# The first feed-forward layer of a four-layer block, from every expert for every token to blocks of routed rows

## The chip, the cores and the metric

One core of a Trainium2 chip runs the whole program. The metric is the device time of one execution in microseconds; three executions were timed and one was profiled. TensorE is the matmul engine, VectorE (DVE in the profile), ScalarE (ACT) and GpSimd (POOL) work on tiles in SBUF, SyncE (SP) issues most DMAs; indirect DMAs are issued by GpSimd.

## The reference, cut to what matters

`x` has 16 sequences of 256 tokens, 4096 tokens of 256 channels. Four layers follow one another, each on the layer-normalised `x` and added to `x`: a linear ("lightning") attention with decay, 16 heads of 16; a feed-forward layer with 32 experts of 96 hidden units; a causal attention with 16 query heads and 4 key heads of 128; a feed-forward layer with 16 experts of 176 units, the best 2 for each token, and a shared expert. The change is in the second of them:

```
logits = x @ gate_weight.T ; probs = softmax(logits)              # 32 experts
top_vals, top_idx = top_k(probs, 8)
renorm = top_vals / max(sum(top_vals), 1e-12)
num_keep = min(sum(cumsum(renorm) < 0.8) + 1, 8)                  # 1 to 8 of the 8
rw = top_vals * (arange(8) < num_keep) ; rw = rw / max(sum(rw), 1e-12)
combine = sum(one_hot(top_idx, 32) * rw, axis=1)                  # [tokens, 32], mostly zeros
for each expert e:   g, u = split(x @ gate_up[e].T)               # 96 and 96
                     out += (silu(g) * u) @ down[e].T * combine[:, e]
```

## The kernel before, in words

Tokens are in 32 tiles of 128, one token on each partition. fp32 products are made of three products of split numbers (`HALVES`: low by high, high by low, high by high, in fp32r), so each product in the text is three matmuls for each 128 rows of contraction. The program has stages one after another, each a block in which every engine runs its own list of instructions and waits on semaphores.

- `lightning_phase`, the first attention: 16 steps of two tiles. VectorE weighs the scores with the decay table (`weigh`, 16 operations of 384 columns a step), normalises the tile of the next step (`normalise`), adds the result (`add_result`) and takes the statistics of the tile after that. TensorE's order is written out in `step`. GpSimd adds the output bias and computes the inverse deviations. SP loads `x` two steps ahead (`load_behind`) and stores results, and sends ahead the weights of the next stage (`next_weights`, about 9 MB).
- `ffn_phase`, the first feed-forward layer, dense: 8 steps of four tiles. The 3072 hidden units of all experts are 24 chunks of 128. For each chunk TensorE makes gate and up for 512 tokens (12 matmuls of 512 columns) and the down product (12 of 256); VectorE multiplies by the unit's weight of the token (`by_unit`, zeros where the expert isn't chosen). The routing of the next step is spread over the chunks (`shift`, `probabilities`, `running_shares`, `keep_by_share`, `combine`). Beside it SP clears the buffer `rows_by_expert` of the last layer, 8 DMAs of 9472 KB (`clear`).
- `grouped_phase`, the second attention: 16 steps of two tiles; the routing of the last layer (`Routing`) goes along, and its rows are scattered by expert with indirect DMAs on GpSimd (`scatter`). SP loads `x` two steps ahead and, at the start, the stage's weights and those of the last layer.
- `run_experts`: the last tile's routing, a table of blocks (`make_table`), then 80 blocks of 128 rows, each of one expert, written out one after another. SP reads the block's first row from the table into a register (`value_load`), loads 128 rows (ring of 4 buffers) and stores the result of the block 8 before (`LAG`). TensorE in iteration i does `gate_up(i)`, `transpose_x(i + 2)`, `transpose_h(i - 1)`, `project_down(i - 2)`.
- `fetch_back`: each token's two results are fetched by indirect DMAs and added, beside the shared expert.

```
def store(b):
    sp.wait_ge(y_ready, b + 1)
    sp.dma_start(sorted_y[b * P:(b + 1) * P, :], y[:, b % RING]).then_inc(y_stored[b % RING], 16)
for b in range(BLOCKS):
    row = sp.value_load(table[0:1, b, 0:1], min_val=0, max_val=ROWS - P)
    if b >= RING:
        sp.wait_ge(tr_ready, b - RING + 1)
    sp.dma_start(xb[:, b % RING], sorted_x[bass.ds(row, P), :]).then_inc(loaded[b % RING], 16)
    if b >= LAG:
        store(b - LAG)
```

Of the kernel before, what the change touches and what calls it, by code (L numbers as in the profile page):

```python
# [4 lines left out]
F32 = mybir.dt.float32  # L5
F32R = mybir.dt.float32r
# [24 lines left out]
I32 = mybir.dt.int32  # L31
GU1 = 2 * I1
# [4 lines left out]
ZEROS = 2 * C  # L37

# [7 lines left out]
class Chain:  # L46
# [8 lines left out]

    def add(self, instruction):
        instruction.then_inc(self.sem, 1)
        self.n += 1
# [8 lines left out]
def move_x(sp, steps, tiles, src, dst, xin, results_at, loaded, result_ready, results, stored, behind=None, beside=None, one_more=True):  # L67

    def load(step, buf):  # L70
        sp.dma_start(xin[:, buf], src[:, bass.ds(step * tiles, tiles), :]).then_inc(loaded[buf], 16)

    def store(step, buf):
        sp.wait_ge(result_ready, results * (step + 1) + 1)
        sp.dma_start(dst[:, bass.ds(step * tiles, tiles), :], results_at[buf]).then_inc(stored, 16)

    sp.sem_inc(result_ready, 1)
    sp.sem_inc(stored, 16)
    load(0, 0)  # L80
    load(1, 1)
    if behind is not None:
        behind(sp)
    with sp.Fori(0, steps // 2 - 1) as i:
        for u in range(2):

            store(2 * i + u, u)
            load(2 * i + u + 2, u)
            if beside is not None:
                beside(sp, 2 * i + u + 2)  # L90
    store(steps - 2, 0)
    if one_more:
        load(0, 0)
    store(steps - 1, 1)
    sp.wait_ge(stored, 16 * (steps + 1))
    sp.wait_ge(loaded[0], 16 * (steps // 2 + (1 if one_more else 0)))

def ffn_phase(nc, tag, banks, w, weights_loaded, weights_value, down_loaded, src, dst,
              experts, hidden, routed, keep, behind, beside, beside_done):  # L100
# [4 lines left out]
    T = 4  # L105
    TOK = T * P
    STEPS = NT // T
    NCH = -(-hidden // P)
    WEIGHED = routed // P
    REP = P // experts  # L110

    STATS, NORM, TR0, TR1, LOGITS = 2, 5, 7, 9, 11
    SHIFT, EXPS, PROBS, SHARES, CHOOSE, COMB, COMB_T = 12, 13, 14, 15, 16, 17, 19
    COPY0, COPY1, COPY_COMB = 8, 10, 20

    with ExitStack() as ctx:
        def sb(name, shape, dt=F32):
            return ctx.enter_context(nc.sbuf_tensor(f"{tag}_{name}", shape, dt))
# [2485 lines left out]
```

## Time and profile before

| | us |
|---|---|
| median of 3 runs (2683.31 to 2694.3) | 2688.42 |
| the profiled execution | 2690.73 |
| its span, first to last instruction | 2689.1 |
| TensorE busy in the span | 2396.3 (89%) |
| VectorE busy | 1857.1 (69%) |
| ScalarE busy | 1236.0 (46%) |
| GpSimd busy | 309.3 (12%) |

Busy times are those of instructions on the engine; matmuls overlap in their pipeline, so TensorE's busy time is no measure of how full it is. From start to start of two matmuls in a row is the time that one costs.

### The profile page before, as it was taken

How to read it: one execution, taken by the hardware profiler on the slowest of the kernel's cores; microseconds unless marked ns; L12 is line 12 of the kernel's file. 1: busy time of each engine (PE TensorE's matmuls, PEld its weight loads, DVE VectorE, ACT ScalarE, POOL GpSimd, SP SyncE). 2: the span in 40 equal slices, each digit the busy share in tenths (PEclk: the TensorE clock that was granted, in tenths of full speed). 3: DMA queues.
4: the chain of work that ended last, by engine and by line, in shares of the span. 5: the costliest groups of instructions: out<-in, count | busy, mean ns of one | idle time of the engine just before them, and what ended most of it. 6: DMA issues, size and time to landing. Idle time of an engine off the chain costs nothing. (4 is left out here: it accounts for less than half of the span.)

```text
span 2689.1 us, 51961 instructions
## 1 busy us (share of the span) xinstructions
PE 2396.3 (89%) x16848; PEld 2116.9 (79%) x16848; DVE 1857.1 (69%) x4774; ACT 1236.0 (46%) x3455; POOL 309.3 (12%) x393
## 2 busy tenths in 40 slices
PE   6999499999999999977988988898888889659988
PEld 5777388888888888866887878787888788559977
DVE  5777656656656566547777777777777787586656
ACT  3222333333333333326666666666666666634422
POOL 3111200000000000000011111111101111140054
PEclk9999699999999999998999999999999999879989
DMA  5100613042240440013000000000000000233354
GB/s 196 35 32 24 256 58 147 15 162 78 84 162 2 160 159 5 17 60 138 9 21 22 21 22 21 22 21 22 21 22 21 22 21 17 54 105 116 120 178 145
DMA packets 90027, 188.77 MB, mean 70 GB/s; under 512 B 9403, under 2 KB 31291, under 8 KB 88891
## 3 DMA queue, kind: packets, MB, share of 16 engines
q1 hardware_dynamic: 82323, 164.30, 17.3%
q0 software_dynamic: 7424, 20.98, 2.3%
q8 instruction: 146, 2.39, 0.4%
q14 instruction: 134, 1.10, 0.1%
HBM read 67.81 MB, written 117.44 MB: 69 GB/s over the span
## 5 line engine op out<-in xcount | busy, mean ns | idle before, releaser
L358 ACT CAST f_h_high<-f_gated 128x256 fp32r<-128x256 f32 x384 | 142.9, 408 | 416.8 <-DVE f_gated L530 416.8
L513 DVE TENSOR_TENSOR f_gated<-f_silu,bank 128x512 f32<-128x512 f32 x193 | 132.8, 688 | 288.9 <-PE bank L265 246.6
L1599 ACT ACTIVATE ga_probs<-bank,ga_bias 128x128 f32<-128x128 f32 (+1 forms) x512 | 215.6, 435 | 232.8 <-DVE ga_bias L1738 232.4
L1461 PE MATMUL bank<-ga_kr,ga_q 128*128 128x128 f32 (+1 forms) x1024 | 211.5, 330 | 18.0 <-issue 12.9
L307 PE MATMUL bank<-down_low,f_h_high 128*128 128x256 f32 x768 | 218.7, 285 | 5.2 <-DVE f_h_low L536 5.2
L307 PE MATMUL bank<-f_down_high,f_h_low 128*128 128x256 f32 x768 | 216.1, 281 | 0.0
L307 PE MATMUL bank<-f_down_high,f_h_high 128*128 128x256 f32 x768 | 215.9, 281 | 0.0
L1607 ACT ACTIVATE ga_probs<-ga_probs,ga_rinv 128x128 f32<-128x128 f32 (+1 forms) x512 | 208.6, 469 | 0.0
L1362 DVE TENSOR_TENSOR ga_by_sin<-ga_raw,sin_q 64x512 f32<-64x512 f32 x256 | 175.7, 686 | 8.0
L345 ACT ACTIVATE f_silu<-bank 128x512 f32<-128x512 f32 x193 | 115.2, 597 | 138.3 <-PE bank L265 138.1
L1472 PE MATMUL bank<-ident,ga_probs 128*128 128x128 f32 x768 | 131.1, 280 | 44.9 <-ACT ga_probs L1607 44.7
L536 DVE TENSOR_TENSOR f_h_low<-f_gated,f_h_high 128x256 fp32r<-128x256 f32 x384 | 146.5, 423 | 26.4
L265 PE MATMUL bank<-f_hT_low,f_gate_high 128*128 128x512 f32 x386 | 155.5, 403 | 8.9 <-issue 4.5
L307 PEld LDWEIGHTS bank<-down_low,f_h_high 128*128 128x128 f32 x768 | 145.7, 190 | 15.0 <-DVE f_h_low L536 7.6
L1444 PE MATMUL bank<-ga_hT_low,ga_wq_high 128*128 128x256 f32 x512 | 155.9, 304 | 1.4 <-DVE wq_low L1707 1.4
L1484 PE MATMUL bank<-ga_probsT,ga_v 128*128 128x256 f32 x512 | 156.5, 388 | 0.0
L265 PE MATMUL bank<-f_hT_high,gate_low 128*128 128x512 f32 x386 | 156.4, 405 | 0.0
L265 PE MATMUL bank<-f_hT_high,up_low 128*128 128x512 f32 x386 | 154.0, 399 | 0.0
L953 DVE TENSOR_TENSOR la_weighted<-bank,la_decay 128x384 f32<-128x384 f32 x256 | 126.0, 550 | 40.1 <-PE bank L789 39.6
L530 DVE TENSOR_TENSOR f_gated<-f_gated,f_by_unit 128x256 f32<-128x256 f32 x384 | 146.1, 422 | 10.9 <-issue 4.4
L265 PE MATMUL bank<-f_hT_high,f_gate_high 128*128 128x512 f32 x386 | 153.0, 396 | 0.0
L1461 PEld LDWEIGHTS bank<-ga_kr,ga_q 128*128 128x128 f32 x1024 | 135.6, 193 | 21.8 <-issue 14.3
(338 smaller groups left out, 7336.1 us busy)
## 6 DMA issues: line engine op xcount, KB each, us to landing
rows_by_expert<-zeros SPq DMA_DIRECT2D x8, 9472.0 KB, 28.8
ex_xb<-rows_by_expert SPq DMA_DIRECT2D x80, 128.0 KB, 2.0
results_by_expert<-ex_y SPq DMA_DIRECT2D x80, 128.0 KB, 1.7
gu<-in_gu SPq DMA_DIRECT2D x1, 5632.0 KB, 25.1
f_xin<-x_after SPq DMA_DIRECT2D x9, 512.0 KB, 4.8
la_xin<-in_x SPq DMA_DIRECT2D x16, 256.0 KB, 2.7
x_after<-la_xout SPq DMA_DIRECT2D x16, 256.0 KB, 2.0
x_after<-f_rows SPq DMA_DIRECT2D x8, 512.0 KB, 3.2
```

Of the source, the lines that this page charges most:

```text
L265: last = nc.tensor.matmul(banks_of[r][0:m], wt[a][:, k, j * P:j * P + m], hT[c][:, b, k, :], start=((k, a, c) == products[0]), stop=((k, a ...
L307: last = nc.tensor.matmul(y_banks[k // 2][:, (k % 2) * C:(k % 2 + 1) * C], h[a][0:m, r, k * P:(k + 1) * P], down[c][0:m, j, :], start=(j = ...
L358: nc.scalar.copy(h[0][0:m, r, at], gated[0:m, r, at]).then_inc(high_h_ready, 1)
L513: nc.vector.tensor_tensor(gated[0:m, r], silu[0:m, r], up_banks[r][0:m], ALU.mult).then_inc(gated_ready, 1)
L530: nc.vector.tensor_tensor(gated[0:m, r, at], gated[0:m, r, at], by_unit[0:m, u, at], ALU.mult).then_inc(whole_ready, 1)
L536: nc.vector.tensor_tensor(h[1][0:m, r, at], gated[0:m, r, at], h[0][0:m, r, at], ALU.subtract).then_inc(h_ready, 1)
L1362: return eng.tensor_tensor(by_sin[to, r], raw[frm, r], w[f"sin_{side}"][frm].unsqueeze(1).to_broadcast([half, 2, TOK]), ALU.mult)
L1444: last = nc.tensor.matmul(bank[:, c * TOK:(c + 1) * TOK], wt[a][:, k, ch * HD:(ch + 1) * HD], hT[b][:, k, :], start=((k, a, b) == products ...
L1461: nc.tensor.matmul(s[:, c0:c0 + keys], qh[:, tile * P:(tile + 1) * P], kv[:, 0:keys], start=(tile == 0), stop=False, skip_group_check=True)
L1484: nc.tensor.matmul(out, v[:, 0, cols], probsT[:, hd % 2, 0:TOK], start=True, stop=False)
L1599: last = nc.scalar.activation(probs[:, r, c], s[:, c], ACT.Exp, bias=bias[:, r, tile:tile + 1], accum_out=rsum[:, r, tile:tile + 1])
L1607: last = nc.scalar.activation(probs[:, r, cols], probs[:, r, cols], ACT.Identity, scale=rinv[:, r, tile:tile + 1])
```

## The change

The dense stage is replaced, and its work is spread over three stages:

- In the first attention's steps a new class `FirstRouting` routes the tiles of the step before. VectorE gets `place` (of step t-2), `statistics`, `normalise`, `low`, `shift`, `divide`, `running_shares`, `keep_by_share` and `choose` (of step t-1); TensorE gets 4 transposes, 12 logits products and 4 products that count ranks; ScalarE two operations; GpSimd another inverse deviation and 16 indirect DMAs, each of which scatters 128 rows of 288 numbers (256 channels and the token's 32 weights) to the region of the expert that the token has in that place. Places that aren't kept go to spare rows.
- SP's clears of `rows_by_expert` move from the removed stage into the first attention's loop, two ahead of it and one for every two steps.
- A new stage `first_experts`: routing of the last tiles, tables, 32 DMAs that clear the 128 rows behind the end of each expert's rows, splitting of all experts' weights, then 288 blocks of 128 rows in the manner of `run_experts`. GpSimd picks each block's weight column; VectorE multiplies it in with the gate. The result copies alternate between VectorE and ScalarE.
- In the second attention `x` plus the eight results of each token are made by GpSimd: 16 indirect fetches a step, 14 of which add to what is in SBUF, in two sums that are joined by one add. A fetch that adds to a sum waits for the one before.
- The first attention's result stays in SBUF for its routing; the weights of the last layer's gate and up products are loaded at the start of `run_experts`, in four pieces, and no longer during the second attention.

```
+class FirstRouting:                                  # T = 2, rows of C + E0 = 288 numbers, K0 = 8
+    def scatter(self, pool, n, b, k, by_expert):
+        pool.wait_ge(self.idx_ready, n + 1)
+        for s in range(K0):
+            self.nc.gpsimd.indirect_dma_start(
+                out=by_expert[:, :], out_offset=bass.IndirectOffsetOnAxis(ap=self.idx[:, b, k, s:s + 1], axis=0),
+                in_=self.rows[:, b, k], in_offset=None).then_inc(self.scattered, 16)
...
+    def inverse_deviation(self, pool, n, reused=True):
+        if reused:
+            pool.wait_ge(self.scattered, 16 * K0 * self.T * (n - 1))
+        pool.wait_ge(self.var_ready, n + 1)
...
 def lightning_phase(...):                            # SP
             load_behind(0, 2, 0)
+            clear(sp, 0)
+            clear(sp, 1)
             with sp.Fori(0, (STEPS - 4) // 2) as i:
                 for u in range(2):
                     load_behind(2 * i + u + 1, 2 * i + u + 3, 1 - u)
                     store(2 * i + u, u)
+                clear(sp, i + 2)
...
             def step(t, u, loads, adds=True, look=True):          # GpSimd
                 add_bias(1 - u, loads)
+                routing.inverse_deviation(pool, t - 1, ...)
+                routing.scatter(pool, t - 2, u, 0, rows_by_expert)
                 if look:
                     inverse_deviation(t + 2)
+                routing.scatter(pool, t - 2, u, 1, rows_by_expert)
...
                 project_k(t + 1, 1)                               # TensorE
+                pe.wait_ge(k_ready[0], PAR * (t + 2))
+                routing.transposes(pe, t - 1, 1 - u, proj_banks[0])
                 outputs(t, u, 3)
+                pe.wait_ge(k_ready[1], PAR * (t + 2))
+                routing.logits(pe, t - 1, proj_banks[1])
                 project_v(t, 1 - u)
                 scores(t + 1, 1 - u, 0, 0)
                 scores(t + 1, 1 - u, 0, 1)
+                routing.ranks(pe, t - 1, proj_banks[0])
...
                     add_result(t - 1, 1 - u, filled(t, OUT))      # VectorE
+                routing.place(dve, t - 2, u, proj_banks[0])
+                routing.statistics(dve, t - 1, xout[:, 1 - u])
                 weigh(t, 1, range(2), first)
                 low_hT(t + 1)
                 weigh(t, 1, range(2, GROUPS), first)
+                routing.normalise(dve, t - 1, 1 - u, xout[:, 1 - u])
                 weigh(t, 2, range(GROUPS), first)
                 weigh(t, 3, range(GROUPS), first)
+                routing.low(dve, t - 1, proj_banks[0])
                 statistics(t + 2, u, loads)
                 low_of(oT[1], o_banks[u], oT[0]).then_inc(o_copied, 1)
+                routing.shift(dve, t - 1, proj_banks[1])
                 copy_v(t, 1 - u)
+                routing.divide(dve, t - 1)
+                routing.running_shares(dve)
+                routing.keep_by_share(dve)
+                routing.choose(dve, t - 1, 1 - u)
...
-            ffn_phase(nc, "f0", banks, ...)
+def first_experts(...):                               # RING, LAG = 4, 6
+        def load(b):
+            row = sp.value_load(table[0:1, 0, b:b + 1], min_val=0, max_val=E0 * REGION0)
+            if b >= RING:
+                sp.wait_ge(tr_ready, b - RING + 1)
+                sp.wait_ge(weight_ready, b - RING + 1)
+            sp.dma_start(xb[:, b % RING], rows_by_expert[bass.ds(row, P), :]).then_inc(loaded[b % RING], 16)
+        def store(b):
+            sp.wait_ge(y_ready[b % 2], b // 2 + 1)
+            sp.dma_start(results_by_expert[(b + 1) * P:(b + 2) * P, :], y[:, b % RING]).then_inc(y_stored[b % RING], 16)
+        sp.wait_ge(ends_ready, 1)
+        for e in range(E0):
+            row = sp.value_load(end_rows[0:1, e:e + 1], min_val=0, max_val=E0 * REGION0 - P)
+            sp.dma_start(rows_by_expert[bass.ds(row, P), :], zeros[:, 0:WIDTH]).then_inc(padded, 16)
+        sp.wait_ge(table_ready, 1)
+        sp.wait_ge(padded, 16 * E0)
+        sp.wait_ge(routing.scattered, 16 * K0 * NT)
+        for b in range(BLOCKS0):                      # 288
+            load(b)
+            if b >= LAG:
+                store(b - LAG)
...
+        for b in range(BLOCKS0):                      # GpSimd
+            e = pool.value_load(table[0:1, 1, b:b + 1], min_val=0, max_val=E0 - 1)
+            pool.wait_ge(loaded[b % RING], 16 * (b // RING + 1))
+            nc.gpsimd.tensor_copy(weight[:, b % WEIGHTS:b % WEIGHTS + 1], xb[:, b % RING, bass.ds(e + C, 1)]).then_inc(weight_ready, 1)
...
+        for i in range(BLOCKS0 + 2):                  # TensorE
+                experts[i] = pe.value_load(table[0:1, 1, i:i + 1], min_val=0, max_val=E0 - 1)
+                gate_up(i, experts[i])                # 6 matmuls of 192 columns
+                transpose_x(i + 2)                    # 2
+                transpose_h(i - 1)                    # 1
+                project_down(i - 2, experts.pop(i - 2))   # 3 of 256
...
+        for i in range(BLOCKS0 + 2):                  # VectorE; ScalarE: take_silu(i), copy_x(i + 2), copy_h(i - 1), copy_y odd
+                gate(i)
+                low_x(i + 2)
+                low_h(i - 1)
+            if i >= 2 and i % 2 == 0:
+                copy_y(i - 2)
+            if i >= RESULTS_AT and (i - RESULTS_AT) % 4 == 0 and (i - RESULTS_AT) // 4 < NT // EACH_PLACES:
+                find_results((i - RESULTS_AT) // 4)   # RESULTS_AT = 48
...
 def grouped_phase(...):                              # GpSimd
+            def gather(step, rounds):
+                for r in rounds:
+                    for half in range(2):
+                        for k in range(T):
+                            if r > 0:
+                                pool.wait_ge(gathered[half][k], 16 * (K0 // 2 * step + r))
+                            s = 2 * r + half
+                            op = {} if half == 1 and r == 0 else {"compute_op": ALU.add}
+                            nc.gpsimd.indirect_dma_start(
+                                out=sums[half][:, k], out_offset=None, in_=results_by_expert[:, :],
+                                in_offset=bass.IndirectOffsetOnAxis(ap=places_now[:, k, s:s + 1], axis=0),
+                                **op).then_inc(gathered[half][k], 16)
+            def step(t, u, fetch=True, look=True):
+                routing.inverse_deviation(pool, t - 1)
+                find(t + 2)
+                gather(t + 2, range(0, 2))
+                inverse_deviation(t + 1)
+                gather(t + 2, range(2, K0 // 2))
+                join(t + 2, u, t)
+                routing.scatter(pool, t - 1, sorted_x, rows_of)
```

## Rows read from the trace of the kernel before

**Rows 1.** Stages: us, busy time of each engine, clock, DMA share, GB/s.
```profile
0.00:292.00 292.00, 253.18 (x2880) 199.94 (x2880) 201.03 (x436) 76.64 (x149) 52.59 (x69) 0.98 0.19 68
...
292.00:1198.00 906.00, 863.12 (x4944) 755.11 (x4944) 553.48 (x1471) 312.45 (x640) 25.87 (x20) 0.96 0.26 97
...
1198.00:2333.00 1135.00, 986.70 (x7084) 892.37 (x7084) 866.62 (x2322) 717.29 (x2323) 130.91 (x217) 0.98 0.08 30
...
2364.00:2563.00 199.00, 176.56 (x1280) 170.75 (x1280) 139.29 (x350) 77.30 (x253) 24.10 (x12) 0.95 0.34 107
```
**Rows 2.** One step of the first attention, same view.
```profile
156.00:172.00 16.00, 15.04 (x180) 11.87 (x179) 11.65 (x28) 4.06 (x8) 2.21 (x3) 1.00 0.09 33
```
**Rows 3.** Timeline of VectorE, first attention: start, us, idle before it.
```profile
171.46 1.95 DVE L953 TENSOR_TENSOR la_weighted<-bank,la_decay 128x384 f32<-128x384 f32 x4 [1.61 <-PE bank L789]
```
**Rows 4.** Timeline of TensorE, logits of the dense stage.
```profile
814.96 0.26 PE L244 MATMUL bank<-f_router_high,f_hT_low 128*128 128x32 f32 x1
...
817.42 0.26 PE L244 MATMUL bank<-f_router_high,f_hT_high 128*128 128x32 f32 x1
```
**Rows 5.** Timeline of all engines, expert loop.
```profile
2479.72 0.28 PE L1979 MATMUL bank<-ex_down_high,ex_h_low 88*128 x1
...
2479.84 0.28 PE L1979 MATMUL bank<-ex_down_high,ex_h_high 88*128 x1
...
2480.31 0.41 DVE L2077 COPY ex_y<-bank 128x256 f32<-128x256 f32 x1
...
2480.75 0.33 SPq L1910 DMA_DIRECT2D results_by_expert<-ex_y  x1
...
2481.82 0.33 SPq L1919 DMA_DIRECT2D ex_xb<-rows_by_expert  x1
```
**Rows 6.** The block loads of the expert loop, by tile.
```profile
DMA to landing us min/median/max: 1.8/2.0/3.7
```
**Rows 7.** Timeline of GpSimd, scatters of the second attention.
```profile
1369.43 0.98 POOL L1224 DMA_INDIRECT rows_by_expert<-ro_rows,ro_idx  x1 [0.30 <-issue]
```
**Rows 8.** Waits of TensorE in the expert loop: total, times, longest.
```profile
PE bank L1968 <- DVE ex_gated L2066: 1.7, 1, 1.7
```
**Rows 9.** Timeline of VectorE, start of the expert stage.
```profile
2337.76 0.75 DVE L1076 BATCH_NORM_STATS2 ro_stats<-x_attended 128x6 f32<-128x256 f32 x2 [6.05 <-PEq L1258]
...
2353.19 0.17 DVE L2087 TENSOR_TENSOR ex_count<-ro_next_slot,first_slot 128x16 f32<-128x16 f32 x1
```
**Rows 10.** Timeline of VectorE, routing of the dense stage.
```profile
835.36 0.18 DVE L424 TENSOR_REDUCE f_tsum<-f_top 128x4 f32<-128x32 f32 x1
...
836.89 0.17 DVE L435 TENSOR_TENSOR f_cum<-f_cum 128x16 f32<-128x16 f32 x1
...
839.55 0.17 DVE L442 TENSOR_SCALAR f_active<-f_cum 128x28 f32<-128x28 f32 x1
...
840.60 0.18 DVE L452 RECIPROCAL f_rsum<-f_tsum 128x4 f32<-128x4 f32 x1
```
**Rows 11.** DMA issues: count, KB each, median us from issue to landing.
```profile
rows_by_expert<-zeros SPq DMA_DIRECT2D x8, 9472.0 KB, 28.8
...
router<-in_router SPq DMA_DIRECT2D x1, 32.0 KB, 18.1
...
rows_by_expert<-ro_rows,ro_idx POOLq DMA_INDIRECT x64, 2.4
...
fb_fetched<-results_by_expert,result_at POOLq DMA_INDIRECT x64, 3.0
```
**Rows 12.** Timeline of SP, start of the first attention.
```profile
35.68 1.75 SPq L661 DMA_DIRECT2D la_xin<-in_x  x2
...
65.74 0.35 SPq L671 DMA_DIRECT2D x_after<-la_xout  x1
```
**Rows 13.** Timeline of VectorE, start of the second attention.
```profile
1205.44 0.75 DVE L1679 BATCH_NORM_STATS2 ga_stats<-ga_xin 128x6 f32<-128x256 f32 x2 [11.21 <-DMA masked<-in_masked]
```
**Rows 14.** Two microseconds after those logits, view of rows 1.
```profile
820.00:822.00 2.00, 2.00 (x7) 1.56 (x6) 0.00 (x0) 0.00 (x0) 0.00 (x0) 0.53 0.00 0
```

More of the change, by code:

```diff
@@ L64, in done @@
         assert self.n == self.per, (self.n, self.per)
[L67 to L96, printed above, removed]
@@ L99, in ffn_phase, with __init__ @@
[L99 to L116, printed above, removed]
+class FirstRouting:
+    T = 2
+    WIDTH = C + E0
+    def __init__(self, nc, at, w, places):
+        self.nc, self.w, self.places = nc, w, places
+        T = self.T
@@ new lines, in round_router, with statistics @@
+    def round_router(self, act):
+        self.nc.scalar.copy(self.router[0][:], self.w["router"][:]).then_inc(self.router_high_ready, 1)
+    def statistics(self, dve, n, x):
+        nc, chain = self.nc, self.steps
+        chain.start(n)
+        for k in range(self.T):
+            chain.add(nc.vector.bn_stats(self.stats[:, k], x[:, k]))
+        chain.wait()
+        dve.sem_inc(self.apart, 1)
+        for k in range(self.T - 1):
+            chain.add(nc.vector.bn_aggr(self.mv[:, k], self.stats[:, k]))
+        nc.vector.bn_aggr(self.mv[:, self.T - 1], self.stats[:, self.T - 1]).then_inc(self.var_ready, 1)
@@ new lines, in divide @@
+    def divide(self, dve, n):
+        nc, chain = self.nc, self.steps
+        dve.wait_ge(self.exp_ready, n + 1)
+        chain.add(nc.vector.reduce_sum(self.tsum[:], self.expd[:], AX.X))
+        chain.wait()
+        chain.add(nc.vector.reciprocal(self.rsum[:], self.tsum[:]))
+        chain.wait()
+        chain.add(nc.vector.tensor_tensor(self.probs[:, :, 0:E0], self.expd[:], self.per_token(self.rsum[:], E0), ALU.mult))
+        chain.wait()
+        dve.sem_inc(self.apart, 1)
+        for k in range(self.T):
+            chain.add(nc.vector.max(self.top[:, k], self.probs[:, k, 0:E0]))
@@ new lines, in _ @@
+            for n in range(2):
+                find(n)
+                gather(n, range(K0 // 2))
+                join(n, n)
+                if n == 0:
+                    pool.wait_ge(weights_loaded, weights_value)
+                inverse_deviation(n)
+            find(2)
+            gather(2, range(K0 // 2))
+            join(2, 0, 0)
+            with pool.Fori(0, (STEPS - 4) // 2) as i:
+                step(2 * i + 1, 1)
+                step(2 * i + 2, 0)
+            step(STEPS - 3, 1)
```

1137 lines of the change are left out of this document (657 added, 480 removed).

## The prediction

> **What bounds the kernel now.** I read the stages first [rows 1]. The first feed-forward stage takes 906 us, a third of the span, and TensorE is busy in 863 of them: it is bound by TensorE, which multiplies every token with every expert. TensorE also leads the first attention, where one step of two tiles takes 16 us, 15.04 of them TensorE and 11.65 VectorE [rows 2]; VectorE's idle time there is waiting for TensorE, as the 1.61 us before the last set of scores shows [rows 3]. The second attention is left nearly whole by the change, and its steps have GpSimd idle for most of their time (131 busy of 1135 us). So the question is what the 906 us shrink to, and what is paid in the two stages around them.
>
> **What is removed.** The dense stage: 906 us.
>
> **The block loop.** In the expert loop there is already code of the same shape. Narrow matmuls go out 0.112 us apart ((817.42 - 814.96) / 22 steps) [rows 4], 256-column ones 0.12 us apart [rows 5]. A new block has 3 transposes and 6 gate/up products of 192 columns at 0.112, and 3 down products at 0.12: 1.37 us of TensorE. ScalarE and VectorE have some 0.8 and 1.0 us each, by the widths of the same rows. Neither is what I take as the bound. SP's loop is: the store goes out when the result is copied, the next load 1.07 us after the store (it reads the block's row from the table first), and a load 0.38 us ahead of the next store, so SP alone needs 1.45 us. And the new loop keeps a store only 6 blocks behind its load (8 in the old loop), so the load of block b+1 stands on SP behind the wait for the result of block b-6, and TensorE for that load two blocks later. By the times of one round [rows 5]: from the last down product (2479.84) to the store (2480.75) 0.91; to the next load 1.07; landing L; 0.1 for the semaphore. TensorE wants that load two blocks and 0.79 us after that same down product (the 0.12 of the product and 0.67 of gate/up). So two periods = L + 1.29. The old loop's load lands in 1.8, 2.0 (median) to 3.7 us [rows 6]. With L = 2.0 the period is 1.65; the new rows are an eighth longer, so I take L = 2.1 and **1.70 us**. 288 blocks: 490 us. Bounds: 1.45 (SP alone; 418 us) and 2.5 (L at its longest, 3.7; 720 us). Per block GpSimd also reads a table entry and copies one column. No row shows GpSimd reading a register; from the nearest, SP's 1.07 us for the same read and a DMA, and the 1.27 us between two scatters [rows 7], it fits inside 1.7 us; the lower bound is no cost.
>
> In blocks 48 to 76, eight pieces of the result table are inserted in VectorE's order, three passes over 1024 elements each. The old loop does one such piece, and TensorE waited 1.7 us for it [rows 8]; with less slack per block I take 2.5 us each: **20 us** (0 to 28).
>
> **The stage's start.** In the old expert stage VectorE starts 6.05 us late, and from its statistics to its first table operation 15.4 us pass [rows 9]. The new chain is longer by the two runs of small operations [rows 10] (1.71 and 1.23 us), so slots and expert ends are known some 25 us in. Then SP clears the end of each expert's region: 32 times a table read and a DMA, 1.07 us each [rows 5], 34 us; the last 16 scatters on GpSimd (16 x 1.27 = 20 [rows 7]) and the splitting of the weights on VectorE are covered by it. Then the landing and the first load, 5 us, and 3 us to fill the loop: **67 us** (55 if pads go out faster, 80 if splits slow down). The last stores add 5. The new stage: 67 + 490 + 20 + 5 = **582 us** for 906.
>
> **The first attention.** Per step VectorE gets 46 more operations. In the routing of the dense stage ten of the chain take 1.71 us with their waits, seven 1.23 [rows 10]: 0.173 each, so 41 small ones 7.1 us. Five are wide; by the 0.49 us (1.95 for four) of a 384-column one [rows 3] they are 2.3 us. That is 9.4, taken as 10 because some small ones are 64 wide. VectorE's occupied time becomes 11.65 + 10 = 21.7 of a step. Its idle time was 16 - 11.65 = 4.35; three new round trips come on top (rows to TensorE, ScalarE and back; logits to the shift; picks to ranks to slots), 1 us each by the 1.61 us wait [rows 3]: **29 us** a step. Lower bound 26, if the old waits cover the new. GpSimd has 16 scatters at 1.27 = 20.3 us a step, its old 2.21 us [rows 2], another deviation of 1.1 and waits for the scatters to land (2.4 [rows 11]): 26, just under. Behind its wait for the last scatters stand the deviations that VectorE's normalising waits for, so anything slower than 1.4 us a scatter lengthens the step. Fifteen steps grow by 13 us: **195 us** (150 to 255).
>
> The eight clears of 9472 KB move here, 28.8 us each [rows 11]. Two are put on SP's queue right behind the load of step 2, which goes out at 35.7 us [rows 12], ahead of the load of step 3. A 32 KB load behind 6 MB of weights took 18.1 us to land [rows 11], so loads on this queue wait for what stands before them: that load lands at about 36 + 58 + 3 = 97 us. Its statistics are wanted before the end of step 1, which is at 65.7 now [rows 12], about 69 with the added work: a stall of **28 us** (0 if the queue doesn't hold it back). The later clears go out every second step, with about 45 us until the next load is wanted: hidden.
>
> **The second attention and after.** A step needs 16 fetches, 20 us of GpSimd, of which each round of four (5.1 us to issue) waits for the one before; a plain fetch lands in 3.0 us [rows 11]. What an accumulating fetch takes, no row shows: from 3.0 up. GpSimd has more than 50 us free in each step of some 69 (1135 us over 16 steps and a start), and the fetch runs a step ahead, so up to 13 us each it costs nothing; I take 3 to 5. The start isn't covered: 16 fetches, a landing, the joining add, 28 us, less the 10 of the 11.21 us for which this start waits for weights now [rows 13]: **18 us** (10 to 60). In the expert stage the 5632 KB of gate/up weights are now loaded at its start instead of during the attention; first steps and the split of the down weights come later: **10 us** (0 to 20).
>
> **Sum**, against the profiled execution's 2690.7 us (span 2689.1; 2.3 us above the median of the runs): -906 + 582 + 195 + 28 + 18 + 10 = -73, which makes **2618**; I give 2620 us.
>
> **The clock.** After the narrow logits products, TensorE's granted clock stood at 0.53 for two microseconds while it was busy [rows 14], its lower level; in the step shown [rows 2] it is 1.00. In the new first attention TensorE waits some 5 us of each step for VectorE's chain and has 12 narrow products. At the lower level its 15.04 us are 28, with the 20 new matmuls 32, no longer beside VectorE but in turn with it: 33 us a step, 60 us more in the stage, 2680. By rows I put most of a step at full speed.
> The Trainium skill (TensorE: Matmul & The Clock Gate, "HAM oscillation — how this bites in real kernels") says that bursts of matmuls between waits can each begin cold, every time round; by it all fifteen steps would be the 33 us ones. No row of a loop like this one decides it.
>
> **Rivals.**
> (a) The forecast, 2560 to 2680: 0.50.
> (b) First attention at the lower clock, 2680, no change to speak of. For it: the idle tail in each step. Against it: the second attention keeps 1.00 with TensorE idle for a tenth of a step. 0.14.
> (c) Slower: the load's landing sets the blocks. At L = 3.7 the period is 2.5, 230 us more, 2850. It decides from L = 2.7 (period 1.99, +84 us). For it: the store ahead of each load and more traffic per microsecond than in the old loop [rows 6]. Against it: the median there is 2.0. 0.17.
> (d) Better: the old waits cover the routing (26 us), no stall, SP's 1.45 us a block: 2620 - 45 - 28 - 72 = 2475. For it: nothing but the stores' distance stands against 1.45. 0.14.
> (e) The sums by accumulating fetches don't come free: a fetch of 15 us makes GpSimd's step 75 us, 6 us over, and the start 60: about 2745. Nothing in the rows speaks for it but that it is unseen. 0.05.
>
> **Numbers.** About 0.5% (13 us) is what a measurement of this kernel tells from no change. Faster: (a) and (d), with a third of (b): 0.69; same: most of (b): 0.09; slower: (c), (e): 0.22. The range 2500 to 2770 leaves out the far parts of (c) and (d).
>
> **What would show it.** Right: first-attention steps of 29 us with VectorE over 70% busy; a hole before 100 us with the load of step 3 landing at about 97; 34 us of pad issues; blocks 1.7 us apart, with TensorE waiting for loads; second-attention steps unchanged. Wrong: blocks over 2 us, a clock of 0.5 in a whole stage, GpSimd without idle time in second-attention steps.

## The result and the profile after

The changed kernel takes 2745.45 us (median of 4, 2740.22 to 2747.62) against 2688.17 (2683.31 to 2694.3): a ratio of 1.0209, 95% interval 1.0183 to 1.0235. It is slower by 57 us where 70 us less were forecast; the time lies inside the range of 2500 to 2770, on the side of the slower rivals. The profiled execution's span is 2744.5 us, 55 more than before; by the working of the prediction it would have been 2616.

First the busy time of each engine by stretches of the changed kernel (columns as in [rows 1]): the first attention, the new stage's start, its blocks, the second attention's start, its steps, and the rest. The last two rows are pieces of the third.

```profile
0.00:524.00 524.00, 356.66 (x3180) 283.79 (x3180) 340.49 (x1160) 86.49 (x180) 285.39 (x323) 0.76 0.69 250
524.00:601.00 77.00, 10.01 (x36) 6.88 (x36) 41.81 (x84) 20.76 (x13) 48.52 (x39) 0.52 0.40 139
601.00:1200.00 599.00, 485.32 (x3441) 425.07 (x3439) 343.63 (x1038) 262.30 (x1004) 56.43 (x284) 0.95 0.44 134
1200.00:1248.00 48.00, 1.41 (x7) 0.85 (x7) 0.81 (x4) 0.72 (x3) 25.10 (x18) 0.54 0.68 189
1248.00:2276.00 1028.00, 892.57 (x6369) 805.32 (x6370) 792.14 (x2090) 644.66 (x2089) 540.81 (x468) 0.97 0.27 50
2276.00:2744.00 468.00, 391.25 (x2657) 358.77 (x2655) 309.76 (x779) 201.22 (x578) 113.43 (x106) 0.92 0.37 118
...
700.00:800.00 100.00, 76.59 (x419) 69.01 (x418) 65.66 (x154) 33.36 (x122) 9.65 (x36) 0.75 0.33 100
...
820.00:1120.00 300.00, 246.09 (x1837) 214.17 (x1835) 167.75 (x536) 138.91 (x536) 28.24 (x153) 1.00 0.47 144
```

To compare with the forecast I measure between the same instructions in both kernels: the last result of the first attention (289.01 before, 524.12 after), the first and last gating of a block (601.4 and 1199.5), the first and last statistics of the second attention (1205.44 and 2221.8 before; 1247.94 and 2276.0 after), the end.

| part | forecast | measured | off by |
|---|---|---|---|
| first attention grows | 223 | 235 | +12 |
| new stage, start to first block | 67 | 77 | +10 |
| blocks with result-table pieces | 510 | 598 | +88 |
| from the last block into the second attention (before: 12.5 from the last matmul) | 35 | 48 | +13 |
| second attention's steps grow | 0 | 12 | +12 |
| the rest grows | 10 | 1 | -9 |

(A few us of these are borders of stages that the table cuts otherwise than the prediction; together the parts make 126 of the 128 us between 2616 and 2744.5.) So the blocks carry two thirds of the miss. Two consecutive blocks on TensorE, its weight loads (PEld):

```profile
1000.88 0.28 PE L481 MATMUL bank<-fe_down_high,fe_h_high 96*128 x1
1001.54 0.19 PEld L464 LDWEIGHTS bank<-gu_low,rf_hT_high 128*128 128x128 f32 x1 [0.58 <-issue]
...
1002.91 0.28 PE L481 MATMUL bank<-fe_down_high,fe_h_high 96*128 x1
...
1003.47 0.19 PEld L464 LDWEIGHTS bank<-gu_low,rf_hT_high 128*128 128x128 f32 x1 [0.49 <-issue]
```

From gate/up to the end of the last down product the block takes 1002.91 + 0.12 - 1001.54 = 1.49 us, 0.12 more than priced. Then, ahead of every gate/up, TensorE does nothing for some 0.45 us (its weight loads pause for 0.49), and what ends that is "issue": its own queue, no other engine. Over 230 us of the loop, the waits, and behind them the count of one gate/up product (two a block, so 118.5 blocks, 1.94 us each):

```profile
PEld bank L464 <- issue: 63.0, 118, 0.8
```
```profile
L464 PE MATMUL bank<-gu_low,rf_hT_high 128*128 x237 | 74.1, 313 | 39.9 <-DVE fe_gated L574 25.1 <-DVE rf_hT_low L566 14.8
```

The second view puts the same gap down to VectorE's results, but in the loop's order the products wait for those of a block earlier, which were long there. What stands on TensorE's queue at that place is the read of the block's expert into a register (`pe.value_load`), which my working for a block left out. The timelines don't print register instructions, but the view of the read's own line (`--source L500`) does, over the same 230 us:

```profile
L500 PEldq TENSOR_LOAD <-fe_table x118: 296/306/549, 820.8 to 1048.8; - x118
L500 PEldq FUSED_REGOPS  x118: 151/151/151, 821.4 to 1049.2; - x118
L500 PEldq SEQ_ASSERT  x118: 18/18/18, 821.6 to 1049.4; - x118
```

The stall in the first attention is there: SP's timeline and VectorE's next statistics.

```profile
41.19 22.48 SPq L2729 DMA_DIRECT2D rows_by_expert<-zeros  x2
64.12 24.09 SPq L798 DMA_DIRECT2D la_xin<-in_x  x1
88.41 1.10 SPq L808 DMA_DIRECT2D x_after<-x_first  x1
...
97.90 0.75 DVE L1087 BATCH_NORM_STATS2 la_stats<-la_xin 128x6 f32<-128x256 f32 x2 [23.19 <-DMA la_xin<-in_x]
```

The load of step 3 lands at 97.9, forecast 97; [rows 12] have the first store at 65.74, now 88.41.

### The profile page after: what moved, and what is told of

The parts are those of the page before. It is cut to its first block and busy times, and to the rows that moved or that the text cites. A ratio compares the mean times of both kernels' runs of the same rounds, so it can differ in the third digit from the quotient of the medians.

```text
span 2744.5 us, 58262 instructions
## 1 busy us (share of the span) xinstructions
PE 2137.2 (78%) x15684; PEld 1880.7 (69%) x15684; DVE 1828.7 (67%) x5151; ACT 1216.2 (44%) x3865; POOL 1069.7 (39%) x1237
## 5 line engine op out<-in xcount | busy, mean ns | idle before, releaser
L320 POOL DMA_INDIRECT first_rows_by_expert<-rf_rows,rf_idx x256 | 264.9, 1035 | 79.9 <-issue 79.9
L464 PE MATMUL bank<-gu_low,rf_hT_high 128*128 x576 | 184.3, 320 | 90.0 <-DVE fe_gated L574 48.6
L1638 POOL DMA_INDIRECT ga_even_sum<-first_results_by_expert,ga_places_now x128 | 223.5, 1746 | 63.0 <-issue 37.2
L574 DVE SCALAR_TENSOR_TENSOR fe_gated<-fe_silu,fe_weight,bank 128x96 f32<-128x96 f32 x288 | 90.3, 313 | 235.2 <-ACT fe_silu L519 234.1
L464 PEld LDWEIGHTS bank<-gu_low,rf_hT_high 128*128 128x128 f32 x576 | 115.4, 200 | 143.2 <-issue 143.1
L1638 POOL DMA_INDIRECT ga_odd_sum<-first_results_by_expert,ga_places_now x128 | 193.9, 1515 | 39.0 <-issue 38.4
L464 PE MATMUL bank<-fe_gu_high,rf_hT_low 128*128 x576 | 165.5, 287 | 0.0
L464 PE MATMUL bank<-fe_gu_high,rf_hT_high 128*128 x576 | 164.4, 285 | 0.0
L1766 PE MATMUL bank<-wo_low,ga_attn_high 128*128 128x256 f32 x512 | 147.2, 288 | 2.8 <-DVE ga_attn_low L1972 1.8
L1714 PE MATMUL bank<-ga_hT_high,wq_low 128*128 128x256 f32 x512 | 149.2, 291 | 0.0
```

The costliest lines, as they stand in the source:

```text
L320: self.nc.gpsimd.indirect_dma_start(out=by_expert[:, :], out_offset=bass.IndirectOffsetOnAxis(ap=self.idx[:, b, k, s:s + 1], axis=0), in_= ...
L464: last = nc.tensor.matmul(gu_banks[b % 2][:, 0:GU0], hT[a][:, b % 2, k, :], gu[c][:, bass.ds(e, 1), k, :], start=((k, a, c) == products[0] ...
L1638: nc.gpsimd.indirect_dma_start(out=sums[half][:, k], out_offset=None, in_=results_by_expert[:, :], in_offset=bass.IndirectOffsetOnAxis(ap= ...
L1714: last = nc.tensor.matmul(bank[:, c * TOK:(c + 1) * TOK], wt[a][:, k, ch * HD:(ch + 1) * HD], hT[b][:, k, :], start=((k, a, b) == products ...
L1766: last = nc.tensor.matmul(bank[:, j * C:(j + 1) * C], attn[a][:, hd // 2 % HELD, at:at + P], wo[b][:, hd, :], start=((hd, a, b) == sums[0] ...
```

## The experiments

All edits are to the changed kernel unless said. R is the theory that TensorE's read sets the blocks; L is the prediction's, that the load behind the store does.

**One read, and the stores' distance.** Each alone:

```
-                experts[i] = pe.value_load(table[0:1, 1, i:i + 1], ...)      # e1: read once, ahead of the loop
+                experts[i] = only
-    RING, LAG = 4, 6                                                          # e2
+    RING, LAG = 4, 8
```

> In this kernel TensorE reads one expert number before the loop of the new stage, and every block multiplies with that expert's weights; all else stays. Theory R: TensorE sets the block's period of 1.97 us, with 1.37 us of its products and some 0.55 us in which its own queue reads the next block's expert from the table. Then the period falls to what comes next, SP's 1.45 us or the 1.70 us of the prediction: 288 blocks save 75 to 150 us, 2595 to 2670 us. Theory L, the prediction's: the load's landing, held back by the store 6 blocks behind, sets it; it landed later than thought. Then the period stays 1.97 us and the time 2745 us, within 10.

> The store follows its load by 8 blocks and not by 6, one number changed. Theory L: the wait of the load behind the store goes, the period falls from 1.97 us toward SP's 1.45 us, 70 to 150 us less, 2595 to 2675 us. Theory R: TensorE reads its register as before, the period stays 1.97 us, 2745 us within 10.

2686.57 and 2730.48 us, one execution each. One read: the same count over the same 230 us (128 blocks, 1.80 us), and a new wait.

```profile
L464 PE MATMUL bank<-gu_low,rf_hT_high 128*128 x256 | 68.1, 266 | 0.0
```
```profile
PEld bank L453 <- DMA fe_xb<-first_rows_by_expert: 50.5, 108, 1.3
```

The gap is gone, and TensorE waits for loads in 108 of 128 blocks: L is a real bound, 0.10 us above where I had put it, but it stood behind R. The longer distance leaves the steady blocks at 1.95 us. Of its 15 us some 10 are in the stage's blocks (588 us for 598); between 700 and 800 us 449 matmuls run in place of 419, which is 5 of them, perhaps because more blocks in flight carry the loop over VectorE's long pieces. Another 7 are in the first attention (455 us from its first result to its last, for 462), which this edit doesn't touch.

**Both gone.** The edits of e1 and e2 together.

> One read of TensorE before the loop (every block multiplies with the weights of the first block's expert), and the store 8 blocks behind its load. The read alone taken away left 1.80 us a block, with TensorE waiting for loads in nearly every block. Theory R: the reads and the prediction's load chain are two bounds, one behind the other; with both gone the blocks go down to SP's 1.45 us or to TensorE's 1.37: 288 x 0.35 = 100 us below the run with one read, 2580 to 2610 us. Rival: the loads' landing itself is the bound, not the store ahead of them; then it stays at 1.80 us and some 2680 us.

2644.49 us, one execution; 137 blocks in 230 us, 1.68 us each. Against e1 the stage's blocks take 505 us for 540; 10 us more of the gain are in the first attention, which the edit doesn't touch. SP's timeline:

```profile
1001.07 0.33 SPq L406 DMA_DIRECT2D fe_xb<-first_rows_by_expert  x1
1001.45 0.42 SPq L410 DMA_DIRECT2D first_results_by_expert<-fe_y  x1
1002.66 0.33 SPq L406 DMA_DIRECT2D fe_xb<-first_rows_by_expert  x1
```

SP is now nearly without a pause: 0.38 to the store, 1.21 to the next load, 1.60 us a block; 137 such rounds are 219 us, and its waits for results are another 10 of the 230. The forecast's lower bound for SP was 1.45. So three bounds stand close behind one another: 1.94 (TensorE with its read), 1.80 (load behind the store), 1.60 (SP); the first two were taken away by edits, the third is read from the trace alone.

**The read in another place.** The read of block i + 1 behind the gate/up products of block i, alone (e3) and with the distance of 8 (e4).

> TensorE reads the expert of the next block right behind the six gate/up products of this one, and no longer behind the three down products. Theory R: six products of 0.112 us (0.67 us) stand before the read in place of three of 0.12 (0.36 us), so at least 0.3 us of the gap of 0.46 to 0.7 us goes: 288 x 0.3 = 86 us less, 2650 to 2670 us, and 2610 to 2640 if the whole gap goes. Theory L: no change, 2745 us. A third possibility: the read waits until TensorE has finished what stands before it; then the gap only moves to behind the gate/up products and the time stays 2745 us, while the run with one read is faster.

> Both the early read and the store 8 blocks behind. Theory R with the prediction's chain as the bound behind it: with the read hidden, the early read alone stops at about 1.65 to 1.70 us a block, and the longer distance lets it go to 1.45: 2595 us against 2655 to 2670 for the early read alone. If the stores' distance was never a bound: the same as the early read alone, within 8 us.

2724.32 us (ratio 1.0123, 1.0095 to 1.0151) and 2719.73 (1.0099, 1.0068 to 1.0131). The gap moves to behind the six products and keeps most of its size; blocks take 1.93 and 1.90 us. In e4:

```profile
1002.85 0.19 PEld L464 LDWEIGHTS bank<-fe_gu_high,rf_hT_high 128*128 128x128 f32 x1
1003.39 0.20 PEld L453 LDWEIGHTS bank<-ident,fe_xb 128*128 128x128 f32 x2 [0.35 <-issue]
```

The third possibility of that expectation is nearest: little of the read is covered by products that stand ahead of it. The line of e4's read shows why: it starts when the fourth of the six products has begun to load its weights (1002.62 in the timeline), so that again only two or three of them are left to cover it.

```profile
L503 PEldq TENSOR_LOAD <-fe_table x1: 297/297/297, 1002.7 to 1002.7; - x1
```

**Four experts a read, and what a read consists of.** e6 fills four registers with one read, with LAG 8; e14 is the kernel with all four edits below, with the bounds checks of TensorE's reads left out; e15 is the changed kernel with its one read a block, LAG 6, and no checks.

```
+                if i % 4 == 0:
+                    _, some = nc.values_load_multi_w_load_instructions(table[0:1, 1, i:i + 4], engines=[PE],
+                                  min_val=0, max_val=E0 - 1)              # e14, e15: + skip_runtime_bounds_check_because=...
```

> TensorE reads the experts of four blocks by one instruction that fills four registers, and the store is 8 blocks behind; nothing is left out. Theory R, with a read's cost mostly one trip to the table whatever it brings: a quarter of 0.55 us a block is left, so the period is that of the run with one read and this distance plus 0.14 us: 1.6 us, 288 x (1.95 - 1.6) = 100 us below the run with only the longer distance, 2620 to 2645 us. If each number of a read is its own trip, nothing is won: 2720 us.

> The same kernel as the one with all four edits, with one difference: the eight bounds checks behind each read of four expert numbers on TensorE's queue are left out. Theory: the trip itself is most of the 1.44 us that a read of four holds TensorE; without the checks 1.2 us or more stay, 72 x 0.2 = 15 us less at most. Rival: the checks are half of it: 72 x 0.7 = 50 us less, down to SP's 1.60 us a block.

> The changed kernel, with one read a block, stores 6 blocks behind and no bounds checks on TensorE's reads. If the read is the cost: 1.9 us a block in place of 1.95, 2725 to 2745 us. If the two checks are half of the gap: 1.80 us a block, where the load's landing takes over, and 2690 to 2705 us, as with one read before the loop (2687).

e6: 2687.97 us (0.9989, 0.9971 to 1.0007). e15: 2720.05, one execution. e14: 2599.34 (0.9678, 0.9659 to 0.9698). The pauses ahead of gate/up over the same 230 us in e6, e14 and e15, in this order (us in total, times, longest; the last row is e15's wait for loads):

```profile
PEld bank L464 <- issue: 49.6, 33, 1.7
```
```profile
PEld bank L464 <- issue: 11.7, 34, 0.5
```
```profile
PEld bank L464 <- issue: 31.0, 115, 0.5
...
PEld bank L453 <- DMA fe_xb<-first_rows_by_expert: 16.0, 32, 1.5
```

By the pause of the weight loads: one number with its check 63.0 / 118 = 0.53 us. One number without: 31.0 / 115 = 0.27. Four with their checks: 49.6 / 33 = 1.50. Four without: 11.7 / 34 = 0.34. So the trip to the table leaves some 0.3 us uncovered whether it brings one number or four, and the check of each number adds 0.26 to 0.29. The reads' own lines agree: one load serves four numbers, but each number has its register operation and its assert (one read of the kernel with all four edits; then one of e14, which has neither):

```profile
L501 PEldq FUSED_REGOPS  x4: 146/148/151, 1004.6 to 1005.4; - x4
L501 PEldq SEQ_ASSERT  x4: 18/18/18, 1004.8 to 1005.6; - x4
L501 PEldq TENSOR_LOAD <-fe_table x1: 330/330/330, 1004.2 to 1004.2; - x1
```
```profile
L501 PEldq TENSOR_LOAD <-fe_table x1: 331/331/331, 1002.2 to 1002.2; - x1
```

My expectations for e6 (the trip is the cost) and for e14 were wrong, and the rival of e14 holds: 52 us. The changed kernel without checks (e15) stops at 1.85 us a block, where TensorE still pauses for the read and waits for some loads too; at 2720 it is above the 2690 to 2705 that I gave for checks of half the gap. e14 gets to 1.69, near SP's 1.60.

**The pieces of the result table.** e6 with 32 pieces of 256 elements a pass, one every 7 blocks, in place of 8 of 1024, one every 4 (`EACH_PLACES = 1`).

> The same, and the table of results is found in 32 pieces of 256 elements a pass, one every 7 blocks, in place of 8 pieces of 1024, one every 4. Theory: the eight pieces cost some 33 us because VectorE's three long passes outlast the slack of the blocks around them, and TensorE's clock falls in the waits (0.75 there); small pieces of some 1.2 us fit or cost 0.5 us each: 15 to 30 us less than the kernel with four reads. Rival: VectorE's order is as full with 32 small pieces, each with its own chain of waits: no change or up to 15 us more.

2668.10 us (0.9927, 0.9900 to 0.9953), 20 less than e6. The stretch from 700 to 800 us in e6 and then in e7:

```profile
700.00:800.00 100.00, 75.38 (x498) 70.56 (x496) 69.56 (x176) 39.63 (x147) 9.43 (x40) 0.83 0.39 116
```
```profile
700.00:800.00 100.00, 81.09 (x645) 76.53 (x644) 67.18 (x217) 49.74 (x189) 10.29 (x54) 0.97 0.50 150
```

645 matmuls for 498, and a granted clock of 0.97 for 0.83. But the pieces now go on to a later block, and between 820 and 1050 us there are 1460 matmuls for 1555: the blocks as a whole take 527 us for 541. Some 8 more of the 20 are in the second attention, whose steps take 1021 us together for 1029; all six kernels with small pieces have 1020 to 1024 there. Why is open.

**The clears.** The changed kernel with sixteen halves, each behind a step's store, none ahead of the load of step 3:

```
-            clear(sp, 0)
-            clear(sp, 1)
...
                     store(2 * i + u, u)
+                    clear(sp, i, u)          # 19 and 18 of the 37 parts
```

> The changed kernel with only its clears cut in halves, one behind the store of each step and none ahead of the load of step 3. Theory of the prediction: the stall of 23 to 28 us in the second step goes, 2720 us. If the clears' traffic also lengthens the steps that they stand in (29.7 us on average, 26.8 to 36), steps become even and shorter by another 10 to 20 us: 2700 to 2710. Rival: the load only waits in another place, for halves in each step, and GpSimd's scatters set the steps: 2735 to 2745.

2716.88 us (1.0118, 1.0089 to 1.0147): 28.6 less than the change. The first store goes out at 62.87 where it was 88.41:

```profile
62.87 0.36 SPq L808 DMA_DIRECT2D x_after<-x_first  x1
```

The second goes out at 87.75 for 109.40, so the stall was worth 22 us. Later steps take 28.8 us for 29.7. That may be no effect: among the ten kernels that have the changed kernel's first attention and its clears, the time from its first result to its last goes from 452 to 466 us.

**All four edits.**

> Four experts a read, stores 8 blocks behind, 32 small result pieces and the half clears together; nothing left out. If the causes are separate places of one line, the gains add: 2668 less the 28 us that the half clears gave the changed kernel, 2640 us, 1.8% below the kernel before. If the half clears' later traffic meets a block loop that is now faster: 2650 or more.

2651.32 us (0.9853, 0.9831 to 0.9876), 17 less than e7 and not 28. The first attention's last result does come 27 us earlier (494.9 for 522.2), but the blocks take 533 us for 527 and the second attention's steps 1024 for 1021; why, no run shows. With e14's edit this is the 2599.34 above, the fastest kernel of the study: 3.2% below the kernel before.

**What sets the first attention's steps.** On the kernel with all four edits. e10 moves the rank products behind the next step's output projection; e13 puts 20 products of 256 columns, read by nobody, ahead of them.

> The same, and in the first attention TensorE makes the output projection of the next step before the products that count ranks, so that its wait of some 4 us for VectorE's picks at the end of each step has work in it. Theory: that wait is on the path that sets the step (TensorE has 4.1 us idle there and then 2.7 us of projection at the lower clock before VectorE's next sets): 2 to 3 us a step, 30 to 40 us less than the kernel without it. Rival: VectorE's own chain sets the step, and TensorE would have waited later: within 8 us.

> The kernel with all four edits that beat the one before, and 20 more matmuls of 256 columns in each step of the first attention, which stand ahead of TensorE's wait for VectorE's picks and whose result nobody reads. Theory K: the lower clock that TensorE takes on after that wait lengthens the steps; with the wait filled the granted clock of the stage rises from 0.76 toward 0.9 and the steps shorten by 1.5 to 3 us: 20 to 45 us less, 2605 to 2630. Rival V: VectorE's and GpSimd's chain sets the steps whatever TensorE's clock is: within 8 us of 2651; and if the clock stays low, the extra matmuls take 4.3 us, longer than the wait, and it is slower by up to 15 us.

2657.44 us (0.9878, 0.9861 to 0.9894) and 2655.87 (0.9882, 0.9865 to 0.9899): 5 or 6 more, not less; the stage itself, from its first result to its last, takes 448 and 446 us for 436. The same 360 us of the stage in e9, e10 and e13:

```profile
120.00:480.00 360.00, 266.25 (x2432) 212.01 (x2436) 256.00 (x904) 55.61 (x119) 227.70 (x255) 0.76 0.72 262
```
```profile
120.00:480.00 360.00, 292.55 (x2368) 231.26 (x2364) 245.59 (x861) 56.19 (x120) 223.05 (x249) 0.72 0.71 256
```
```profile
120.00:480.00 360.00, 297.80 (x2588) 242.33 (x2588) 246.47 (x876) 55.75 (x120) 222.69 (x249) 0.82 0.70 254
```

In e13 the granted clock rose by 0.06, and VectorE got through fewer instructions (876 for 904). So neither edit helped, and what sets the step stays open. The clock isn't ruled out: e13's steps alternate between some 29 us at a granted clock of 0.88 and some 32 us at 0.74, with the same instructions in both, and the trace doesn't say which of the two brings the other.

```profile
174.80:204.10 29.30, 23.27 (x220) 19.20 (x221) 21.11 (x76) 4.68 (x10) 18.32 (x22) 0.88 0.74 266
204.10:236.50 32.40, 27.56 (x220) 22.39 (x220) 21.33 (x76) 4.68 (x10) 19.48 (x22) 0.74 0.66 239
```

**The new stage's start.** On the kernel with all four edits: half of the pads on ScalarE's queue, and 8 of the 32 scatters at the end of the first attention. The edit also has e10's move of the rank products in it, which the expectation doesn't say.

> As the first of these four, and the new stage's start is shortened at both of its long pieces: half of the 32 clears behind the experts' rows go out on ScalarE's queue, and 8 of the 32 scatters that stood in the new stage go out at the end of the first attention. Both pieces ended within 1 us of each other in the changed kernel (592 us). Theory: the pads (37 us from the moment that the ends are known) and GpSimd's scatters set the start together: 8 to 12 us less. Rival: something third (table, split weights) sets it: within 5 us.

2666.68 us (0.9914, 0.9898 to 0.9931), 15 more than the kernel with all four edits, and 9 more than e10. In the trace the stage's own part did get shorter, from its first statistics to the first block 62.2 us for 67.4; but the first attention's block now ends only when GpSimd has made the moved scatters, and from the last result to those statistics 19.9 us pass for 10.6. Together that is 4 us more and not 8 to 12 less. The rest of the 15 lies in the first attention, whose last result comes at 507.8 for 494.9, at a granted clock of 0.72 for 0.76 in the 360 us above; that goes with e10's edit, which alone has 510.6 and 0.72.

**Plain fetches.** The changed kernel with `op = {}` in place of `compute_op`, so that each sum holds only the last row.

> The changed kernel with plain fetches in place of accumulating ones in the second attention: each fetch overwrites, so the sums hold only the last place's row. Theory: an accumulating fetch holds GpSimd 0.5 us longer than a plain one (1.53 against 1.00 us), which matters only at the stage's start, where 16 stand on the path: 10 to 15 us less there, steps the same: 2730 us. If the accumulating fetches also stretch the steps (they grew from 67.8 to 68.5 us): another 10 us, 2720. Rival: the start waits for the fetches' landing and for the weights that load beside them, not for the kind of fetch: 2740 to 2745.

2765.24 us, one execution, above every figure that I gave. It can't be compared as a whole: the second attention's steps take 22 us more, and in 780 us of them the granted clock is 0.96 where the changed kernel has 0.99; whether the edit does that, one execution doesn't show. At the start of the stage a plain fetch holds GpSimd 0.95 us, an accumulating one 1.53, and the stage's first statistics come 43.4 us behind the last gating and not 48.4. So 5 us of that start are the kind of fetch; nothing was shown for the steps.

## Why the prediction was wrong

**The step that failed** is the first sum of the block loop: "1.37 us of TensorE". The expert's read on TensorE's own queue, with its bounds check, was in the diff and not in the sum. It adds some 0.45 us that nothing covers, and the products themselves take 0.12 more than priced; TensorE's period becomes 1.94 us, and TensorE, which I did not take as the bound, is it. Shown by taking the read away (1.80 us) and by taking the checks away (1.85), and the gap goes along when the read is moved (1.93). What misled me is [rows 5]: the old loop has the same read with the same check, and its gate/up products follow the last down product by 0.12 us. The trace of before shows what covers it there: the read starts at 2481.1, ahead of all six down products (the first loads its weights at 2481.26, the last at 2481.85), and the weights of the first gate/up product load at 2481.97, without a pause.

```profile
L1993 PEldq TENSOR_LOAD <-table x1: 295/295/295, 2481.1 to 2481.1; - x1
```
```profile
2481.85 0.19 PEld L1979 LDWEIGHTS bank<-ex_down_high,ex_h_high 88*128 88x128 f32 x1
2481.97 0.19 PEld L1959 LDWEIGHTS bank<-gu_low,ex_hT_high 128*128 128x128 f32 x1
```

In the new loop the same instructions take from 1002.6 to 1003.47, also 0.87 us, but only the three down products run beside them (the last loads its weights at 1002.79). So what covers a read is the work that TensorE still has when the read starts; no run changes the old loop to test that.

The Trainium skill (DMA: Bandwidth & Descriptors, "Latency and other measured facts") gives `tensor_load` a floor of some 600 ns. By that page 1.37 + 0.6 = 1.97 us, an estimate near the 1.94 measured, but by chance. The trace differs in the terms: the load itself takes 0.30 us, part of the read is covered, half of what stays open is the check, and the products take 1.49.

**The load behind the store** (1.70 us) was a bound, of 1.80, and hidden. Rival (c), slower by the blocks, came closest in its place and size (a period of 1.99, decided by the loads); its mechanism, a late landing, was not it: the loads land in 2.1 us at the median, as assumed. That rival (e) gives 2745, the time measured, is chance: it needs second-attention steps 6 us longer, and they grew by 0.8.

**The pieces** cost 32 us (419 matmuls in 100 us where the steady loop has 612) and not 20. At 4 us each in place of 2.5, the waits are longer than I took them for, and the granted clock is 0.75 there; what share of the 12 us is the clock's isn't shown.

**The start**: 37.2 us of pads as forecast (34), but the scatters were 32 and not 16, ended within a microsecond of the pads, and the border between the stages adds 10 us.

```profile
555.62 37.20 SPq L417 DMA_DIRECT2D first_rows_by_expert<-zeros  x32
...
591.38 0.96 POOL L320 DMA_INDIRECT first_rows_by_expert<-rf_rows,rf_idx  x1 [0.30 <-issue]
```

**The second attention's start**: an accumulating fetch holds GpSimd 1.53 us and 0.30 to the next, where I counted 1.27 for both; rounds also waited for landings, up to 4.0 us, beside the weights' loads.

```profile
1213.17 0.98 POOL L1638 DMA_INDIRECT ga_odd_sum<-first_results_by_expert,ga_places_now  x1 [0.31 <-issue]
...
1222.31 1.55 POOL L1638 DMA_INDIRECT ga_even_sum<-first_results_by_expert,ga_places_now  x1 [4.04 <-DMA ga_even_sum<-first_results_by_expert,ga_places_now]
1224.16 1.53 POOL L1638 DMA_INDIRECT ga_odd_sum<-first_results_by_expert,ga_places_now  x1 [0.30 <-issue]
```

The steps themselves have GpSimd free for half of their time (541 busy of 1028 us), so rival (e) is out. Of their 0.8 us a step about half goes with the pieces of the result table (e7); I can't say how.

**What was right**: the first attention. Steps of 29.7 us ((524.8 - 109.4) / 14 between stores of SP) for 29, the stall of 23 us for 28 in its place and from its cause. But the reasons are only partly shown, and some of it is luck: VectorE is 70% busy, as said, and TensorE stands at its lower clock for a good part of every step, which is rival (b)'s mechanism. One step:

```profile
456.00:458.00 2.00, 0.92 (x17) 0.68 (x10) 1.34 (x3) 1.11 (x3) 0.00 (x0) 1.00 0.19 74
...
460.00:462.00 2.00, 2.00 (x17) 1.65 (x19) 1.04 (x4) 0.00 (x0) 1.70 (x2) 0.50 0.19 74
...
464.00:466.00 2.00, 0.00 (x0) 0.00 (x0) 1.65 (x12) 0.00 (x0) 1.65 (x2) 0.50 0.38 145
...
470.00:472.00 2.00, 1.52 (x32) 0.93 (x28) 1.95 (x4) 0.00 (x0) 1.26 (x1) 1.00 0.52 203
```

The clock falls a microsecond behind the narrow logits products, stays low through the wait for the picks, and comes back some 10 us later. In other steps it falls only within that wait; behind the wait it stands at 0.50 for 3 us in all 15. The steps took 29.7 us on average all the same and not the 33 that I had worked out for a whole step at that level; the step from 166.2 to 196.9 takes 30.7 us at a granted clock of 0.72, the one behind it 27.9 at 0.87. The rule of the Trainium skill that I cited (TensorE: Matmul & The Clock Gate, "HAM oscillation — how this bites in real kernels") agrees with the trace in that TensorE comes out of this wait at the lower clock in every step.

## What to carry to other kernels

Price each engine's own queue, registers and checks included, before calling its products its cost: a read that one loop hides can stand open in the next, half a microsecond in each of 288 blocks here. Register instructions aren't in the timelines; the view of their source line shows them, in the trace of before too. When a loop has several bounds within a fifth of each other, removing the first buys only the distance to the second, so they have to be found one after another: here TensorE's read, the store ahead of the load, SP's table read. DMAs of megabytes ahead of a small load on the same queue can delay it by all of their time (here the load behind two of 9472 KB landed 57 us after the first of them went out), and smaller pieces behind the loads gave 22 us back.

## What the runs showed of the hardware

- A register read on TensorE's queue is a load of 0.30 us (0.33 for four numbers), and for each number a register operation of 0.15 and an assert of 0.02. In the new loop the load leaves 0.27 us of TensorE uncovered for one number and 0.34 for four, and the check of each number 0.26 to 0.29. Leaving the checks out gave 52 us in 288 blocks.
- The same read costs nothing in the old loop, where it starts ahead of six down products: 0.12 us lie between the last of them and the next gate/up product.
- An indirect fetch that adds to what is in SBUF holds GpSimd some 1.53 us, a plain one 0.95 to 1.00 (e12).
- A DMA instruction that stands behind a large one on SP's queue can itself take long: the load behind two clears shows 24.09 us of issue.
